# A vision tower on one core: rows centred ahead of the experts and the attention, scaled behind the products; the class token's rows on both partition halves

### Which function is being tuned?

```python
h = tokens(x)                              # patch convolution, local attention, class token
h = h + attention_0(layernorm(h))          # causal, weights rounded to integers times a scale
h = h + experts(layernorm(h))              # 8 experts, top 2 by the router, and 2 shared parts
h = h + attention_1(layernorm(h))          # causal, with rotary positions
h = h + bit_ffn(layernorm(h))              # ternary weights, rows rounded to 8 bits

def layernorm(x):                          # the same everywhere in the trunk, no gain, no offset
    return (x - mean(x)) / sqrt(var(x) + 1e-5)

def experts(x):
    p = softmax(x @ router)
    c = top2(p)                            # the two largest probabilities, else 0
    return sum_e c_e * (silu(x @ gate_e) * (x @ up_e)) @ down_e + shared(x)

def bit_ffn(x):
    xq = round8(x)                         # 127 / max|x| of the row
    hid = silu(xq @ gate) * (xq @ up)      # 1,024 wide
    return round8(hid) @ down
```

### Which lines change?

Five things change. (1) Ahead of the experts the rows are only centred, by VectorE, as soon as the mean is there; the reciprocal root goes into the tanh's scale (rstd_half), into the up product's scale or the coefficients (rstd_sq), and into the router's maximum and exponential. (2) The class token's rows in both attentions are centred on VectorE as well, and the scale is put in where ScalarE copies the products out of PSUM. (3) The class token's 64 rows are held on both partition halves: the products that make them are issued twice, and in the feed-forward part each half of the partitions takes one half of the 1,024 columns; a new step, sw, brings the two halves' maxima together. (4) The weights' absolute sums write their unused output to another buffer, so they need not wait for the local attention. (5) The order of the steps on all four engines is new, and so is the table of dummies (38 in place of 53).

The diff, cut to its core:

```diff
 WARM = {
-    ("cv", 1): 4, ("xTm", 0): 11, ("xT0", 2): 2, ("xT1", 0): 2, ("xT1", 2): 9, ("yT1", 1): 5, ("yT1", 2): 11,
-    ("fg", 1): 2, ("fT", 2): 7,
+    ("cv", 1): 3, ("cv", 10): 1, ("qT", 0): 2, ("yT0", 0): 1, ("xTm", 0): 6, ("xT1", 2): 7, ("yT1", 1): 7,
+    ("yT1", 2): 8, ("xTq", 2): 3,
 }
...
-BIASED = (("lo", 0), ("lo", 1), ("at0", 0), ("at0", 1), ("at0", 2), ("moe", 0), ("moe", 1), ("moe", 2), ("at1", 0))
+BIASED = (("lo", 0), ("lo", 1), ("at0", 0), ("at0", 1), ("at1", 0))
...
-        (junk_b,) = views(kvb[:, :, :].rearrange("p i n -> p (i n)")[:, T * 3 * P + T * P:], (2 * INNER, BF16))
+        (junk_b,) = views(cw_sb[:, :, :].rearrange("p c n -> p (c n)"), (INNER, BF16))
...
             def project(layer, j):
...
-                    last = mm(bank[b][0:ROWS[j], 0:C], yT[:, c, j * P:j * P + ROWS[j]], w[:, c, :], c, KC)
+                    if j < 2:
+                        last = mm(bank[b][:, 0:C], yT[:, c, j * P:(j + 1) * P], w[:, c, :], c, KC)
+                    else:
+                        for e in range(2):
+                            last = mm(bank[b][e * NB:(e + 1) * NB, 0:C], yT[:, c, 2 * P:NTOK], w[:, c, :], c, KC)
...
             def ff_up(k):
...
+                            for e in range(2):
+                                last = mm(bank[b][e * NB:(e + 1) * NB, :], xqT[:, c, 2 * P:NTOK],
+                                          wq[:, c, e * 512:(e + 1) * 512], c, KC)
...
+            def swap_max(_):
+                b = claim("sw", 0)
+                te.wait_ge(hmax_ready, 1)
+                mm(bank[b][0:NB, 0:1], ident[:, NB:P], hmx[:, 4:5], 0, 1)
+                mm(bank[b][NB:P, 0:1], ident[:, 0:NB], hmx[:, 4:5], 0, 1).then_inc(full[b], 1)
...
             def abs_b(u):
...
-                if u == 0:
-                    ac.wait_ge(agg_ready, 2)
...
             def route_exp(j):
...
-                ac.activation(rexp[:, j, :], bank[b][:, 0:E], ACT.Exp, bias=rmax[:, j:j + 1],
+                ac.activation(rexp[:, j, :], bank[b][:, 0:E], ACT.Exp, bias=rmax[:, j:j + 1], scale=rstd[:, i:i + 1],
...
             def gate_up(n):
...
-                ac.activation(th[:, n % 2, :, :], o[:, :, 0, :], ACT.Tanh, scale=0.5)
                 if q == 0:
-                    copy(up[:, n % 2, :, :], o[:, :, 1, :]).then_inc(up_ready, 1)
+                    ac.wait_ge(moe_scales, GPSIMD_COUNT["moe", j])
+                ac.activation(th[:, n % 2, :, :], o[:, :, 0, :], ACT.Tanh, scale=rstd_half[:, j:j + 1])
+                if q == 0:
+                    ac.activation(up[:, n % 2, :, :], o[:, :, 1, :], ACT.Copy, scale=rstd_sq[:, j:j + 1]).then_inc(up_ready, 1)
...
             def root(key):
...
+                if key[0] == "moe":
+                    j = key[1]
+                    po.wait_ge(rstd_ready, ROOT[key] + 1)
+                    link(po.tensor_scalar(rstd_half[:, j:j + 1], rstd[:, i:i + 1], 0.5, None, ALU.mult))
+                    po.tensor_tensor(rstd_sq[:, j:j + 1], rstd[:, i:i + 1], rstd[:, i:i + 1], ALU.mult).then_inc(moe_scales, 1)
...
             def route_max(j):
...
-                ve.tensor_reduce(rmax[:, j:j + 1], bank[b][:, 0:E], AX.X, ALU.max, negate=True).then_inc(rt_max, 1)
+                link(ve.tensor_reduce(rmax[:, j:j + 1], bank[b][:, 0:E], AX.X, ALU.max, negate=True))
+                ve.wait_ge(rstd_ready, ROOT["moe", j] + 1)
+                ve.tensor_scalar(rmax[:, j:j + 1], rmax[:, j:j + 1], rstd[:, i:i + 1], None, ALU.mult).then_inc(rt_max, 1)
...
             def route_pick(j):
...
+                ve.wait_ge(moe_scales, GPSIMD_COUNT["moe", j])
+                link(ve.tensor_scalar(rsum[:, j:j + 1], rsum[:, j:j + 1], rstd_sq[:, j:j + 1], None, ALU.mult))
...
+            def centre(key):
+                j, i = key[1], LN[key]
                 ve.wait_ge(var_ready, i + 1)
+                return ve.tensor_scalar(xn[:, j, :], h[:, j, :], mv[:, i, 0:1], None, ALU.subtract)
...
             def ff_scale(j):
...
+                    b = filled("sw", 0)
+                    ve.wait_ge(hmax_ready, 1)
+                    ve.tensor_scalar(hsize[:, col], bank[b][:, 0:1], hmx[:, 4:5], 1.0 / 127.0, ALU.max, ALU.mult
+                                     ).then_inc(free[b], 1)
```

The order of the steps changes throughout; the pieces that the prediction speaks of, first the dummies' neighbours and the end on TensorE, then the absolute sums on ScalarE (absB), and the end on VectorE:

```diff
 TENSOR_ORDER = steps("""
...
-    qkv1.4 yT1.1 ao1.1 ff.1 yT1.2 xTq.1 ao1.2 ff.2 ff.3 fT.0 fT.1 xTq.2 ff.4 ff.5 fd.0 fT.2 fT.3 fd.1 fT.4 fT.5
-    fd.2
+    qkv1.4 yT1.1 ao1.1 ff.1 yT1.2 xTq.1 ao1.2 ff.2 fT.1 ff.3 xTq.2 fT.0 ff.4 fd.0 fT.3 fT.2 sw.0 fd.1 fT.4 fd.2
...
 SCALAR_ORDER = steps("""
...
-    xT0.0 kv.15 qkv0.0 T.16 qkv0.1 T.17 exp0.0 kv.16 kv.17 yT0.0 exp.1 nm.0 xTm.0 gu.0 rexp.0 aggT.1 absB.0
-    absB.1 gu.1 loT.1 lon.1 hT.0 gu.2 lnloT.1 gu.3 n0.1 hT.1 xT0.1 gexp.0 absB.2 qkv0.2 absB.3 qkv0.3 absB.4
+    T.12 conv.17 gq.0 T.13 kv.9 aggT.0 kv.10 absB.0 T.14 kv.11 T.15 loT.0 kv.12 kv.13 lon.0 qT.1 absB.1 lnloT.0
+    q.1 n0.0 kv.14 xT0.0 T.16 T.17 qkv0.0 kv.15 qkv0.1 absB.2 exp0.0 kv.16 kv.17 yT0.0 absB.3 exp.1 absB.4 xTm.0
...
 VECTOR_ORDER = steps("""
...
-    nf.1 div1.2 fx.1 fm.0 fa.1 fm.1 fs.0 att1.2 nf.2 fx.2 fa.2 fa.3 fm.2 fm.3 fs.1 fa.4 fm.4 fo.0 fa.5 fm.5 fs.2
-    fgrid.4 fo.1 fo.2
+    v1.2 fm.0 v1.3 s1.4 att1.1 shift1.2 div1.2 nf.1 fx.1 fa.1 fm.1 fs.0 att1.2 nf.2 fa.2 fx.2 fa.3 fm.2 fm.3
+    fs.1 fa.4 fo.0 fm.4 fs.2 fgrid.4 fo.1 fo.2
```

More of the change, by code:

```diff
@@ L87 @@
 """)
 VECTOR_ORDER = steps("""
[L89 to L93, removed]
@@ new lines @@
+    sclA.0 stat.8 cln.0 stat.9 norm.10 norm.5 intA.0 qst.0 norm.9 norm.7 stat.12 norm.6 qn.0 stat.11 norm.8
+    lap.0 stat.13 norm.12 norm.11 intA.1 norm.13 sc.0 stat.15 stat.14 norm.15 norm.14 sc.1 sc.2 shift.0 div.0
+    weigh.0 agg.0 stat.16 qst.1 G.0 stat.17 qn.1 lo.0 lap.1 lost.0 norm.17 tr.0 norm.16 sc.3 sc.4 s0.0 s0.1
+    shift0.0 div0.0 v0.0 v0.1 sc.5 shift.1 att0.0 nm.0 div.1 weigh.1 rmax.0 a.0 agg.1 pick.0 lo.1 lost.1 a.1 a.2
+    tr.1 gshift.0 a.3 gdiv.0 s0.2 a.4 s0.3 shift0.1 gval.0 div0.1 sclB.0 v0.2 v0.3 moe.0 clr.0 nc.2 att0.1 nm.1
@@ L102 @@
[L102 to L105, removed]
+    add.1 tile.1 tile.0 add.2 add.3 add.4 tile.3 add.5 tile.2 tile.10 tile.4 cls.0 add.10 tile.5 tile.8 add.6
+    tile.7 add.7 add.8 tile.9 tile.6 q.0 add.11 tile.12 add.12 tile.11 tile.13 add.13 tile.15 add.14 add.15
@@ L106 @@
+    tile.14 add.16 add.17 q.1 tile.16 tile.17 lo.0 at0.0 moe.0 hid.0 lo.1 hid.1 at0.1 hid.2 hid.3 hid.4 at1.0
+    at0.2 moe.1 cval.0 swap.1 hid.5 hid.6 hid.7 moe.2 hid.8 hid.9 at1.1 ffn.0 swap.2 swap.3 fsc.0 at1.2 swap.4
+    ffn.1 cval.1 fsc.1 ffn.2 fsc.2
 """)
@@ L249, in vit_tower @@
         gfold = sb("gfold", [P, KC, NB])
[L250 removed]
+        clsb = sb("clsb", [P, C])
         att = sb("att", [P, T * 3 * P + T * P])
@@ L311, in vit_tower @@
         cc = sb("cc", [P, E // 2])
+        rstd_half = sb("rstd_half", [P, 3])
+        rstd_sq = sb("rstd_sq", [P, 3])
         wsum = sb("wsum", [P, 8])
@@ L351, in vit_tower @@
         abs_done, intA, scB_ready, int_half, intB = (sem(n) for n in ("abs_done", "intA", "scB_ready", "int_half", "intB"))
-        xn_ready = {n: sem("xn_" + n) for n in ("at0", "moe")}
+        xn_at0, xn_at0_c, xn_moe = sem("xn_at0"), sem("xn_at0_c"), sem("xn_moe")
         xn_at1 = [sem(f"xn_at1_{j}") for j in range(3)]
@@ L362, in vit_tower @@
         cdn_done = sem("cdn_done")
+        moe_scales = sem("moe_scales")
+        hmax_ready = sem("hmax_ready")
         fx_ready, xq_ready, tscale_ready = sem("fx_ready"), sem("xq_ready"), sem("tscale_ready")
@@ L591, in cls_out @@
                 for c in range(KC):
-                    last = mm(bank[b][0:NB, 0:C], gfold[:, c, :], tw[:, c, W_GP:W_END], c, KC)
+                    for e in range(2):
+                        last = mm(bank[b][e * NB:(e + 1) * NB, 0:C], gfold[:, c, :], tw[:, c, W_GP:W_END], c, KC)
                 last.then_inc(full[b], 1)
@@ L598, in tokens_T @@
                     te.wait_ge(xn_at1[j], 1)
+                elif norm == "moe":
+                    te.wait_ge(xn_moe, VECTOR_COUNT["nm", j])
+                elif j == 2:
+                    te.wait_ge(xn_at0_c, 1)
                 else:
-                    te.wait_ge(xn_ready[norm], SCALAR_COUNT["n0" if norm == "at0" else "nm", j])
+                    te.wait_ge(xn_at0, SCALAR_COUNT["n0", j])
                 turn(chunks(b), xn[:, j, :], ROWS[j]).then_inc(full[b], 1)
@@ L706, in class_fold @@
                 claim("acc", 3)
-                mm(bank[5][0:NB, 0:C], fold, pgv[:, 0, :], 0, 1).then_inc(full[5], 1)
+                for e in range(2):
+                    last = mm(bank[5][e * NB:(e + 1) * NB, 0:C], fold, pgv[:, 0, :], 0, 1)
+                last.then_inc(full[5], 1)
             def grid_T(j):
@@ L721, in ff_up @@
                     for c in range(KC):
-                        last = mm(bank[b][0:ROWS[j], :], xqT[:, c, j * P:j * P + ROWS[j]],
-                                  wq[:, c, half * 512:(half + 1) * 512], c, KC)
-                    last.then_inc(full[b], 1)
+                        if j < 2:
```

(68 more changed lines are left out.)

136 lines of the change are left out of this document (66 added, 70 removed).

### Where does the old version spend its time?

One profiled execution on the slowest core, in us unless ns is written; L12 is line 12 of the kernel. 1 busy time (PEld: TensorE's weight loads), 2 busy tenths in 40 slices (PEclk: granted clock), 3 DMA queues, 4 the chain that ended last, 5 costly groups with the idle time before them and its releaser, 6 DMA issues.

```text
span 208.1 us, 3205 instructions
## 1 busy us (share of the span) xinstructions
PE 187.7 (90%) x1061; PEld 109.9 (53%) x1061; DVE 128.9 (62%) x332; ACT 107.2 (51%) x239; POOL 69.1 (33%) x142
## 2 busy tenths in 40 slices
PE   0999899999999989998788899999999999688873
PEld 0665565554544545533645456735557545475562
DVE  0000266568745897576895678838856856887961
ACT  0000413914557537655129788777766548137852
POOL 1000199857710335300104301325341356306400
PEclk9999999999999999999999999999999999999999
DMA  6999999000000069900000000000000000000001
GB/s 193 426 395 246 393 400 396 19 2 5 0 0 2 0 222 424 403 13 0 0 0 3 2 0 2 0 3 0 0 0 0 3 2 0 0 3 0 0 25 38
DMA packets 5406, 18.82 MB, mean 90 GB/s; under 512 B 816, under 2 KB 2368, under 8 KB 4160
## 3 DMA queue, kind: packets, MB, share of 16 engines
q1 hardware_dynamic: 4432, 17.85, 23.0%
q10 hardware_dynamic: 960, 0.78, 1.3%
HBM read 18.31 MB, written 0.33 MB: 90 GB/s over the span
## 4 chain that ended last, share of the span: by engine, by line
PE 65%; DVE 13%; DMA 8%; ACT 4%; POOL 3%; issue 3%; SPq 1%; DVEq 0%; POOLq 0%; ACTq 0%
PE bank L417 54%; DMA x_sb<-in_xk 8%; PE bank L422 4%; PE bank L456 3%; SPq L378 1%; PE bank L667 1%; DVE stats L1154 1%; DVE prod L1224 1%; ACT pe L769 1%; DVE hmx L1449 1%; DVE prod L1204 1%; DVE sc L1205 1%; PE bank L434 1%; ACT kvb L769 1%; POOL rstd L1055 1%
## 5 line engine op out<-in xcount | busy, mean ns | idle before, releaser
L417 PE MATMUL bank<-tw,lnT 128*128 128x512 f32 x72 | 33.9, 595 | 0.0
L456 PE MATMUL bank<-cw_sb,x_sb 128*64 128x256 f32 (+1 forms) x180 | 22.5, 401 | 5.7 <-DMA x_sb<-in_xk 5.7
L417 PE MATMUL bank<-gu_sb,pe 128*128 128x512 f32 (+1 forms) x80 | 24.8, 499 | 0.6 <-ACT pe L769 0.6
L1154 DVE BATCH_NORM_STATS2 stats<-pe 128x6 f32<-128x256 f32 x18 | 7.4, 412 | 28.3 <-ACT pe L769 28.3
L1055 POOL TENSOR_TENSOR rstd<-veps,nhalf 128x1 f32<-128x1 f32 (+1 forms) x35 | 22.4, 639 | 2.9
L1054 POOL TENSOR_SCALAR veps<-mv 128x1 f32<-128x1 f32 (+1 forms) x35 | 9.5, 272 | 41.4 <-DVE mv L1155 41.2
L417 PE MATMUL bank<-cw_sb,x_sb 128*64 128x256 f32 (+1 forms) x180 | 21.3, 382 | 0.3 <-ACT pe L769 0.3
L783 ACT ACTIVATE lnT<-bank,fc 128x128 f32<-128x128 f32 x36 | 14.4, 456 | 10.8 <-PE bank L422 9.4
L456 PEld LDWEIGHTS bank<-cw_sb,x_sb 128*64 128x64 f32 (+1 forms) x180 | 12.8, 144 | 13.3 <-issue 6.4
L769 ACT ACTIVATE kvb<-bank 128x512 f32<-128x512 f32 (+1 forms) x23 | 13.0, 572 | 10.5 <-PE bank L417 10.5
L417 PEld LDWEIGHTS bank<-tw,lnT 128*128 128x128 f32 x72 | 12.7, 190 | 9.7 <-issue 9.5
(11 more groups left out here) (212 smaller groups left out, 338.1 us busy)
## 6 DMA issues: line engine op xcount, KB each, us to landing
x_sb<-in_xk SPq DMA_DIRECT2D x3, 1152.0 KB, 11.2
gu_sb<-in_moe_gu SPq DMA_DIRECT2D x2, 1024.0 KB, 16.1
x_sb<-in_moe_d SPq DMA_DIRECT2D x1, 1280.0 KB, 7.8
tw<-in_tokw SPq DMA_DIRECT2D x2, 512.0 KB, 20.0
tw<-in_tokw SPq DMA_DIRECT2D x1, 1024.0 KB, 22.5
x_sb<-in_ffg SPq DMA_DIRECT2D x1, 1024.0 KB, 5.1
x_sb<-in_ffu SPq DMA_DIRECT2D x1, 1024.0 KB, 9.8
x_sb<-in_ffd SPq DMA_DIRECT2D x1, 1024.0 KB, 11.8
```

Of the source, the lines that this page charges most:

```text
L417: return te.matmul(o, l, r, start=(c == 0), stop=(c == n - 1))
L456: last = te.matmul(bank[b][v * NB:(v + 1) * NB, cols], xs[0:r, c, v, t, 0, :], cw_sb[0:r, c, :], start=(c == 0 and t % 2 == 0), stop=(c == ...
L1154: link(ve.bn_stats(stats[0:r, i, :], src))
```

### How long did it take before?

| | before |
|---|---|
| time, median of 3 runs | 209.61 us (209.23 to 210.73) |
| the profiled execution: its time / its span | 210.05 us / 208.1 us |
| granted TensorE clock, mean | 1.000 |
| TensorE products, busy | 187.7 us (90%), 1061 instructions |
| VectorE busy | 128.9 us (62%), 332 instructions |
| ScalarE busy | 107.2 us (51%), 239 instructions |
| GpSimd busy | 69.1 us (33%), 142 instructions |
| chain that ended last | TensorE 65%, VectorE 13%, DMA 8%, ScalarE 4%, GpSimd 3% |
| DMA moved | 18.82 MB |

### What was expected?

TensorE, busy for 90% of the span, was taken as the bound, with VectorE setting the pace at the end. Savings of 1.5 + 1.8 + 1.5 = 4.8 us took 209.6 to 204.8 us, range 202.4 to 208.2.

### What happened to the run time?

The kernel now needs 1.0% less time.

| | before | changed |
|---|---|---|
| time, median | 209.61 us (209.23 to 210.73) | 206.94 us (206.62 to 209.25, 5 runs) |
| ratio to before, 95% interval | | 0.9899 (0.9857 to 0.9941) |
| TensorE products, busy | 187.7 us | 183.0 us |
| of these the dummies, busy | 14.7 us | 10.6 us |
| VectorE / ScalarE / GpSimd busy | 128.9 / 107.2 / 69.1 us | 131.6 / 105.6 / 72.1 us |

What follows compares the result with a forecast made beforehand.

Steps and rivals of the forecast that it cites:

- Centring shortens the first expert stage by 1.5 us: First expert stage, variance to transposes: centring on VectorE (0.35 us) replaces 1.9 us of root, shift and normalisation; about 1.5 us goes.
- Most of TensorE's idle time lies in the first loads and behind the last product: Whole span: TensorE busy for 90%, most idle time at those two places, so time is won only where it stands still.
- GpSimd has the scale in time: First expert stage: the scale is needed only at the first tanh, behind transposes and first products, so GpSimd was expected ready.
- The end gets 1.8 us shorter: Class token's end: folding halves onto 128 partitions removes 1.35 us; dummies, a rounding and shorter copies help; 1.8 us in all.
- The swap: Class token's end: swapping the maxima through TensorE gives back about 0.45 us, priced by two transposes.
- Fewer dummies and a lighter ScalarE bring 1.5 us in between: Between first expert stage and end: net three fewer dummies (0.8 us), three fewer ScalarE normalisations of 0.61 us; 1.5 us credited.
- The weights' absolute sums hold up the start, the way to slower: ScalarE, ahead of second window's transposes: sums wait for late loads, TensorE held some 6 us, giving 211 us; slower: 0.06.

### Why was the prediction right in direction and too large?

The forecast was 1.5 us from centring, 1.8 us at the end and 1.5 us in the stretch between; 2.1 to 2.7 us came. The main cause of the difference is the stretch between: it did not get 1.5 us shorter but, by the traces, 1.35 us longer, 89.16 us against 87.81.

The gain that is left rests on centring the experts' rows. With that part alone undone, and its neighbours on the other engines so placed that nothing collided, the kernel took 210.29 us, 1.0021 of the kernel before, against 0.9899 and 0.9921 of it with the change: 2.1 to 2.6 us, as much as the whole measured gain. The other parts together come out at about nothing: in that kernel's trace the start is 1.64 us and the end 1.60 us shorter than before, and the stretch between 2.70 us longer. This prices centring in the new order of steps, where the second and third groups' transposes wait for normalised rows; in the kernel before they did not. What centring alone would win in the old order was not run.

- **Centring shortens the first expert stage by 1.5 us: right.** From the residual sum to the transposes it went from 3.16 to 1.65 us. As that sum itself starts 0.47 us later in VectorE's new order, 1.04 us of it arrive, counted from the last local scores. The forecast looked only at this first group; in the new order centring also spares the second and third groups' transposes waits of 0.73 and 1.35 us.
- **Most of TensorE's idle time lies in the first loads and behind the last product: not quite.** The waits for loads were 5.7 us and the time behind the last product 2.9 us, of 20.4 us in all; 5.9 us lay in the stretch between, beside 8.2 us of dummies.
- **GpSimd has the scale in time: wrong.** The squared scale took 2.41 us where it takes 0.19 us for the other groups, and the first tanh waited 1.48 us for it. With the first pair of products left unscaled, the way from the residual sum to the end was only 0.5 us shorter in the trace, so it is a small part of the difference.
- **The end gets 1.8 us shorter: right.** From the class token's last attention sum to the end of the last sum it went from 14.45 to 12.83 us, 1.6 us. The swap cost 0.69 us of VectorE's waiting rather than 0.45. With the two halves put back alone the stage was 2.1 us longer in the trace, about half of it at a lower granted clock; the kernel took 208.33 us, 0.9949 of the kernel before against 0.9921 with the change, 0.6 us more, and the two intervals overlap.
- **Fewer dummies and a lighter ScalarE bring 1.5 us in between: wrong, and this is the step that failed.** From the first transposes to the class token's last attention sum it is 89.16 us with the change (62.13 + 27.03) and was 87.81 us before (59.82 + 27.99): 1.35 us longer. Both terms came, and more of them than forecast: ScalarE's busy time there fell by 5.1 us (56.84 to 51.77) and the dummies by 2.60 us (8.20 to 5.60). But TensorE's idle time there rose by 3.80 us (5.91 to 9.71), and its work stayed as it was (73.70 and 73.85 us). Dummies stand where TensorE waits anyway, and a lighter ScalarE took no time off this stretch; VectorE and GpSimd, which got the centring and the scales, were 3.0 and 4.9 us busier, in part through holds like the one above. The new waits that the trace names: 1.41 us for the first hidden rows, which the new order asks for earlier and whose product on GpSimd took 1.64 us beside VectorE's sums (0.72 us before); 0.83 us for the first attention's transposed values; in the second attention 1.38 us for VectorE's output (0.68 before) and 1.02 us for GpSimd's product of values and weights (0.37 before, behind six more dummy instructions). They are not priced one by one, so how the 1.35 us divide among them stays open. Putting the old order back in the first group's expert stage did not help: 210.21 us, with the scale held longer and the clock lower.
- **The weights' absolute sums hold up the start, the way to slower: did not happen.** The stretch to the last local scores is 1.81 us shorter in the traces compared (98.34 to 96.53 us). That was not forecast. The waits for the first loads are 1.0 us less in that trace (5.7 and 4.7 us), and they vary between executions of one kernel (7.0 and 4.7 us for the changed one, whose other trace has 99.04 us there), so at least half of it may not be the change. The new order of the convolutions was not tried alone, and the rest stays open.

The terms as the traces give them: 1.81 and 1.04 us gained up to the transposes, 1.35 us lost, 1.62 us gained at the end, 3.12 us in all for these two executions, and 2.1 to 2.7 us for the medians. So the size owes something to luck: 1.81 of the 3.12 us stand in the start, on which the forecast had no term.

### What carries over to other kernels?

A dummy or a wait that is taken out in front of an engine that waits anyway is not time won: add up work, dummies and idle time by stage before crediting it, and credit only what shortens the operand's own chain. A scale that is the same for a whole row can be multiplied in behind a linear product; that takes the root off the way to every group's transposes, and here it paid at the one on the chain of waits and, in the new order, at two more. And a tiny operation on GpSimd is not tiny where VectorE starts a long product of two SBUF tensors beside it; its place has to be looked for on VectorE's list.

### What did the runs show of the hardware?

A GpSimd operation on 128x1 elements that starts while VectorE multiplies two SBUF tensors (128x2304, 2.56 us) ends with VectorE's: 2.41 us instead of 0.19 for the squared scale, 2.36 us instead of 0.26 for the shift, 2.58 us instead of 0.24 for the halved scale: in the changed kernel, in the one with normalised rows put back, and in the one with the expert stage's old order. The Trainium skill says in "SBUF — State Buffer", section "Who interferes with whom", that a VectorE instruction with two SBUF inputs contends with a GpSimd instruction that reads SBUF, and in its summary of rules that the second of the two to issue waits until the first has finished. The traces agree with it, GpSimd's spans being rough. It may go the other way too: VectorE's addition of 128x512 took 1.10 us beside GpSimd's product for the hidden rows (1.64 us), and 0.69 us before, when GpSimd's product (0.72 us) came later:

```profile
106.92 0.69 DVE L1230 TENSOR_TENSOR prod<-prod 128x512 f32<-128x512 f32 x1
...
109.02 0.72 POOL L1089 TENSOR_TENSOR hid<-hid,up 128x256 f32<-128x256 f32 x1 [6.22 <-DVE hid L1394]
```

What such a hold starts can cost more than the hold. With the normalisation put back behind a held shift, TensorE was idle for 4.47 us, then ran at a granted clock of 0.5 (1.2 GHz), the first four expert products took 3.75 us in place of 1.96, and the kernel took 214.80 us; with the same rows and no hold it took 210.29 us.
